# A two-layer graph-attention kernel: joined first loads, idle TensorE products from their own tile, and short tail operations moved between engines

### What is the reference?

```python
h = jnp.maximum(_layernorm(x, axis=-1), 0.0)          # eps 1e-5
for l in range(2):
    m_left = jnp.einsum('bsh,oh->bso', h, W_left[l])
    m_right = jnp.einsum('bsh,oh->bso', h, W_right[l])
    u_left = jnp.einsum('bih,bjh->bij', h, m_left) / temper      # temper = sqrt(384)
    u_right = jnp.einsum('bih,bjh->bij', h, m_right) / temper
    u = u_left * adj_tri + u_left * diag_mask + u_right * jnp.swapaxes(adj_tri, 1, 2)
    delta_exp_u = jnp.exp(u) * adj
    attention = delta_exp_u / (jnp.sum(delta_exp_u, axis=2, keepdims=True) + 1e-10)
    h_lin = jnp.einsum('bsh,oh->bso', h, W_lin[l]) + b_lin[l]
    ctx = jnp.matmul(attention, h_lin)
    h = relu((ctx - mean(ctx)) / (std(ctx, ddof=1) + 1e-3) * ln_a[l] + ln_b[l])
return x + h
```

### What was edited?

The host now gives an extra input, `first_tiles`, that holds for each of 128 partitions W_lin block 0, the first tile of x, and W_lin blocks 1 and 2 side by side. One DMA loads block 0 and tile 0 together, then comes tile 1, then one DMA with blocks 1 and 2, then tiles 2 and 3. The other weights are laid out by the host so that a partition's row is contiguous. The idle products use an own tile of zeros that VectorE sets, and there are 10 at the start instead of 9. The high part of block 0 is copied by VectorE, not by ScalarE. At the end the epsilon terms of graphs 2 and 3 go from VectorE to ScalarE, the sums of the denominators go from VectorE to GpSimd, graph 3's shift stays in its PSUM bank, and the store of graph 2 is issued by ScalarE's queue.

```diff
-    WARM = 9
+    WARM = 10
...
-        w_raw = sb("w_raw", [128, RAWS, CH, H])
+        front = sb("front", [128, GROUP + RAWS * CH, H])
+        w_raw = front[:, 0:RAWS * CH, :].rearrange("p (r c) h -> p r c h", c=CH)
...
-            load_x0(0)
+            at = RAWS * CH - 1
+            sp.dma_start(front[:, at:at + 2, :], first_tiles[0][:, 0:2]).then_inc(x0_loaded[0], 16)
             load_x0(1)
-            load_lin0(0)
-            load_lin0(1)
+            sp.dma_start(front[:, at - 2:at, :], first_tiles[0][:, 2:2 + CH - 1]).then_inc(lin0_loaded, 16)
             load_x0(2)
-            load_lin0(2)
             load_x0(3)
...
-                pe.wait_ge(const_ready, 1)
+                pe.wait_ge(warm_ready, 1)
                 for _ in range(products):
-                    pe.matmul(bank[:, 3, 0:128], ident[:, :], ident[:, :], start=True, stop=True)
+                    pe.matmul(bank[:, 3, 0:128], warm_tile[:, :], warm_tile[:, :], start=True, stop=True)
...
+            def first_linear_high():
+                c = 0
+                dve.wait_ge(x0_loaded[0], 16)
+                dve.tensor_copy(w[HI][:, 0, LIN, c], w_raw[:, RAWS - 1, (c - 1) % CH]).then_inc(lin0_hi[c], 1)
...
+            dve.memset(warm_tile[:, :], 0.0).then_inc(warm_ready, 1)
             x_statistics(0, 0)
...
             x_normalise(1)
+            first_linear_high()
             x_turn(0, 0)
...
             x_turn(0, 0)
-            first_linear_weight(0)
             x_turn(0, 1)
...
+            def last_epsilon(b):
+
+                act.wait_ge(const_base, 7)
+                act.wait_ge(context_mm, GROUP * LAST + b + 1)
+                act.activation(c_eps[:, b:b + 1], context_bank(LAST, b)[:, H:H + 1], ACT.Identity, scale=EPS_LN,
+                               bias=eps_last[:, 0:1]).then_inc(last_eps, 1)
...
             context_square(LAST, 2)
+            last_epsilon(2)
             context_square(LAST, 3)
+            last_epsilon(3)
             rectify(LAST, 2)
+            act.wait_ge(out_done_pool, 1)
+            act.dma_start(out_g[1][:, 2:3], z[1][:, 2:3, :]).then_inc(out_stored, 16)
...
             def scale(t, b):
                 dve.wait_ge(ctx_square, GROUP * group_of(t) + b + 1)
+                if t == LAST and b >= 2:
+                    dve.wait_ge(last_eps, b - 1)
...
+            def last_denominator(b):
+
+                pool.wait_ge(ctx_std, TURNS + b)
+                pool.wait_ge(last_eps, b - 1)
+                pool.tensor_tensor(c_den[:, b:b + 1], c_root[:, group_of(LAST), b:b + 1], c_eps[:, b:b + 1],
+                                   ALU.add).then_inc(last_den, 1)
```

More of the change, by code:

```diff
@@ L3, with adj_gnn_kernel @@
 from contextlib import ExitStack
-def adj_gnn_kernel(nc, x, adj, adj_turned, W_left, W_right, W_lin_turned, b_lin, ln_a, ln_b, out):
+def adj_gnn_kernel(nc, x, first_tiles, adj, adj_turned, W_left, W_right, W_lin_turned, b_lin, ln_a, ln_b, out):
     f32 = mybir.dt.float32
@@ L74, in adj_gnn_kernel @@
         tri = sb("tri", [128, 128])
+        warm_tile = sb("warm_tile", [128, 128])
         lower = sb("lower", [128, 128])
@@ L77, in adj_gnn_kernel @@
         eps_col = sb("eps_col", [128, 1])
+        eps_last = sb("eps_last", [128, 1])
         table_touch = sb("table_touch", [128, 2])
-        x_in = [sb(f"x_in{g}", [128, GROUP, H]) for g in range(GROUPS)]
+        x_second = sb("x_second", [128, GROUP, H])
         adj_in = sb("adj_in", [128, GROUPS, GROUP, 128])
@@ L119, in adj_gnn_kernel, with x_rows, x_row @@
         TURN_BANK = 7
+        def x_rows(g, first, end):
+            at = (RAWS * CH if g == 0 else 0) + first
+            return (front, x_second)[g][:, at:at + end - first, :]
+        def x_row(g, b):
+            return x_rows(g, b, b + 1)[:, 0, :]
         def project_bank(k, first=0, end=GROUP):
@@ L159, in adj_gnn_kernel @@
         x1_loaded = sems("x1_loaded", GROUP)
-        lin0_loaded = sems("lin0_loaded", CH)
+        lin0_loaded = sem("lin0_loaded")
         raw_loaded = sems("raw_loaded", len(WEIGHTS))
@@ L170, in adj_gnn_kernel @@
         weight_lo = sems("weight_lo", len(WEIGHTS))
+        lin0_hi = sems("lin0_hi", CH)
         lin0_lo = sems("lin0_lo", CH)
+        warm_ready = sem("warm_ready")
         const_base = sem("const_base")
@@ L204, in adj_gnn_kernel @@
         ctx_eps = sem("ctx_eps")
+        last_eps = sem("last_eps")
+        last_den = sem("last_den")
         ctx_std = sem("ctx_std")
@@ L238, in adj_gnn_kernel @@
         ROWS = 16 * 3
-        OUT_PARTS = ((out_done, 1, 0, 0, 2), (out_done, 2, 0, 2, 4), (out_done, 4, 1, 0, 2), (out_done_pool, 1, 1, 2, 3),
-                     (out_done, 5, 1, 3, 4))
+        OUT_PARTS = ((out_done, 1, 0, 0, 2), (out_done, 2, 0, 2, 4), (out_done, 4, 1, 0, 2), (out_done, 5, 1, 3, 4))
+        STORES = len(OUT_PARTS) + 1
         @block.sync
@@ L247, in load_raw @@
                 layer, m = WEIGHTS[n]
-                sp.dma_start(w_raw[:, n % RAWS], (W_left, W_right, W_lin_turned)[m][layer].rearrange(
-                    "(c p) h -> p c h", p=128)).then_inc(raw_loaded[n], 16)
+                sp.dma_start(w_raw[:, (n + RAWS - 1) % RAWS], (W_left, W_right, W_lin_turned)[m][layer]).then_inc(raw_loaded[n], 16)
             def load_x0(b):
-                sp.dma_start(x_in[0][:, b, :], x_g[0][:, b]).then_inc(x0_loaded[b], 16)
+                sp.dma_start(x_row(0, b), x_g[0][:, b]).then_inc(x0_loaded[b], 16)
             def load_adj(g):
@@ L256, in load_adj @@
                 sp.dma_start(adj_in[:, g], adj_g[g]).then_inc(adj_loaded[g], 16)
-            def load_lin0(c):
-                sp.dma_start(w_raw[:, 0, c], W_lin_turned[0][c * 128:(c + 1) * 128, :]).then_inc(lin0_loaded[c], 16)
-            load_x0(0)
+            at = RAWS * CH - 1
+            sp.dma_start(front[:, at:at + 2, :], first_tiles[0][:, 0:2]).then_inc(x0_loaded[0], 16)
             load_x0(1)
-            load_lin0(0)
-            load_lin0(1)
+            sp.dma_start(front[:, at - 2:at, :], first_tiles[0][:, 2:2 + CH - 1]).then_inc(lin0_loaded, 16)
             load_x0(2)
-            load_lin0(2)
             load_x0(3)
@@ L271, in _ @@
             for b in range(GROUP):
-                sp.dma_start(x_in[1][:, b, :], x_g[1][:, b]).then_inc(x1_loaded[b], 16)
+                sp.dma_start(x_row(1, b), x_g[1][:, b]).then_inc(x1_loaded[b], 16)
                 if b == 1:
@@ L293, in _ @@
                 sp.dma_start(out_g[g][:, first:end], z[g][:, first:end, :]).then_inc(out_stored, 16)
-            sp.wait_ge(out_stored, 16 * len(OUT_PARTS))
+            sp.wait_ge(out_stored, 16 * STORES)
         @block.tensor
@@ L367, in last_bias @@
                 pe.wait_ge(project_lo, blocks_done(LAST, 3, 2))
-                pe.wait_ge(const_base, 6)
+                pe.wait_ge(const_base, 7)
                 pe.wait_ge(bias_hi, 1)
@@ L413, in product @@
                                      w[ws][:, 0, LIN, c, :], start=start, stop=stop)
-                pe.wait_ge(weight_hi[0], 1)
+                pe.wait_ge(lin0_hi[0], 1)
                 wait_hT(0, HI, 0)
@@ L424, in first_linears @@
                     product(b, HI, LO, 0)
-                pe.wait_ge(weight_hi[0], 2)
+                pe.wait_ge(lin0_hi[1], 1)
                 product(0, HI, HI, 1)
@@ L434, in first_linears @@
                     product(b, HI, LO, 1)
-                pe.wait_ge(weight_hi[0], 3)
+                pe.wait_ge(lin0_hi[2], 1)
                 for b in range(2):
@@ L512, in _ @@
             warm(WARM)
+            pe.wait_ge(const_ready, 1)
             x_turn(0, 0)
@@ L577, in weight @@
                     for c in range(CH):
-                        act.activation(w[HI][:, layer, m, c], w_raw[:, n % RAWS, c], ACT.Identity,
+                        act.activation(w[HI][:, layer, m, c], w_raw[:, (n + RAWS - 1) % RAWS, c], ACT.Identity,
                                        bias=w_neg[:, c:c + 1]).then_inc(weight_hi[n], 1)
                     return
-                act.activation(w[HI][:, layer, m], w_raw[:, n % RAWS], ACT.Copy).then_inc(weight_hi[n], 1)
+                act.activation(w[HI][:, layer, m], w_raw[:, (n + RAWS - 1) % RAWS], ACT.Copy).then_inc(weight_hi[n], 1)
             def first_linear_weight(c):
-                act.wait_ge(lin0_loaded[c], 16)
-                act.activation(w[HI][:, 0, LIN, c], w_raw[:, 0, c], ACT.Copy).then_inc(weight_hi[0], 1)
+                act.wait_ge(lin0_loaded, 16)
+                act.activation(w[HI][:, 0, LIN, c], w_raw[:, RAWS - 1, (c - 1) % CH], ACT.Copy).then_inc(lin0_hi[c], 1)
             def x_turn(g, b):
@@ L609, in x_normalise @@
                 act.wait_ge(x_shifted, b // 2 + 1)
-                act.activation(z[1][:, b, :], x_in[1][:, b, :], ACT.Identity, bias=x_shift[:, b:b + 1],
+                act.activation(z[1][:, b, :], x_row(1, b), ACT.Identity, bias=x_shift[:, b:b + 1],
                                scale=x_rstd[:, 1, b:b + 1]).then_inc(x_normed, 1)
@@ L770, in weight @@
```

(62 more changed lines are left out.)

### What did one profiled run look like?

The page is one execution under the profiler, slowest core; times in us unless marked ns, Lnnn a source line. Parts: engine busy times, 40 slices in busy tenths (PEclk is TensorE's granted clock), DMA queues, the critical chain, the costliest instruction groups (busy, mean ns, idle before and its releaser), DMA issues.

```text
span 122.7 us, 1891 instructions; the slowest of 8 cores (121.9 to 122.7 us)
## 1 busy us (share of the span) xinstructions
PE 115.0 (94%) x680; PEld 104.5 (85%) x680; DVE 93.8 (76%) x226; ACT 62.6 (51%) x130; POOL 9.1 (7%) x24
## 2 busy tenths in 40 slices
PE   4999999999999999999999999999999999999900
PEld 4988888878988888999988888999999999999700
DVE  0767588989686869775799999645969989687891
ACT  4154548496665615756435656637475214732630
POOL 5012000000000030000000020000002200020060
PEclk9999999999999999999999999999999999999995
DMA  3999968999600000000000000000000030300023
GB/s 112 169 255 303 304 141 222 99 137 279 237 18 0 5 0 0 0 0 0 0 5 0 0 0 0 0 0 5 0 0 3 0 128 5 128 0 0 18 110 128
DMA packets 8184, 8.63 MB, mean 70 GB/s; under 512 B 1264, under 2 KB 8176, under 8 KB 8176
## 3 DMA queue, kind: packets, MB, share of 16 engines
q1 hardware_dynamic: 8176, 8.52, 27.1%
HBM read 6.95 MB, written 1.57 MB: 69 GB/s over the span
## 4 chain that ended last, share of the span: by engine, by line
PE 90%; DVE 3%; ACT 2%; issue 1%; POOL 1%; POOLq 0%
PE bank L360 41%; PE bank L404 17%; PE bank L449 14%; PE bank L508 6%; PE bank L302 4%; PE bank L412 3%; PE bank L310 3%; PE bank L327 2%; DVE z L977 1%; ACT e_full L652 1%; DVE u_sum L894 0%; DVE em_full L901 0%; ACT hT_full L646 0%; DVE z L987 0%; POOL c_root L1197 0%
## 5 line engine op out<-in xcount | busy, mean ns | idle before, releaser
L360 PE MATMUL bank<-hT,w 128*128 128x512 f32 (+1 forms) x270 | 53.7, 351 | 0.0
L360 PEld LDWEIGHTS bank<-hT,w 128*128 128x128 f32 x270 | 43.3, 188 | 6.3
L404 PE MATMUL bank<-w,hT 128*128 128x384 f32 x126 | 24.8, 344 | 0.0
L626 ACT ACTIVATE nT<-bank 128x512 fp32r<-128x512 f32 (+1 forms) x30 | 15.1, 509 | 15.8 <-PE bank L360 15.8
L404 PEld LDWEIGHTS bank<-w,hT 128*128 128x128 f32 x126 | 21.6, 188 | 0.5 <-ACT hT L589 0.5
L851 DVE TENSOR_TENSOR nT<-bank,nT 128x512 fp32r<-128x512 f32 (+1 forms) x30 | 17.2, 581 | 4.2 <-ACT nT L626 3.9
L449 PE MATMUL bank<-nT,hT 128*128 128x256 f32 x144 | 18.9, 285 | 0.0
L449 PEld LDWEIGHTS bank<-nT,hT 128*128 128x128 f32 x144 | 18.2, 191 | 0.4 <-DVE nT L851 0.2
L632 ACT ACTIVATE h_lin<-lin_full 128x384 fp32r<-128x384 f32 x15 | 7.8, 525 | 8.5 <-DVE lin_full L857 8.3
L508 PE MATMUL bank<-h_lin,expT 128*128 128x386 f32 (+1 forms) x48 | 10.2, 342 | 0.2 <-ACT h_lin L637 0.2
L857 DVE TENSOR_TENSOR lin_full<-bank,bias_row 128x384 f32<-128x384 f32 x15 | 8.2, 552 | 2.0 <-PE bank L404 2.0
(11 more groups left out here) (77 smaller groups left out, 118.9 us busy)
## 6 DMA issues: line engine op xcount, KB each, us to landing
x_in<-in_x_dram SPq DMA_DIRECT2D x8, 192.0 KB, 7.4
w_raw<-in_L_gnn_W_left_dram SPq DMA_DIRECT2D x2, 576.0 KB, 9.4
w_raw<-in_L_gnn_W_right_dram SPq DMA_DIRECT2D x2, 576.0 KB, 10.5
out_dram<-z SPq DMA_DIRECT2D x3, 384.0 KB, 2.7
w_raw<-_L_gnn_W_lin_turned_dram SPq DMA_DIRECT2D x3, 192.0 KB, 5.0
w_raw<-_L_gnn_W_lin_turned_dram SPq DMA_DIRECT2D x1, 576.0 KB, 13.0
adjT<-in_adj_turned_dram SPq DMA_DIRECT2D x2, 256.0 KB, 7.9
adj_in<-in_adj_dram SPq DMA_DIRECT2D x2, 256.0 KB, 7.9
```

The costliest lines, as they stand in the source:

```text
L360: mm = pe.matmul(project_bank(k, first, end), w[ws][:, layer, m, o, c * 128:(c + 1) * 128], hT[g][hs][:, o, first * S:end * S], start=(i = ...
L404: mm = pe.matmul(linear_bank(t, b)[:, 0:H], hT[g][hs][:, c, b * S:(b + 1) * S], w[ws][:, layer, LIN, c, :], start=(i == 0 and not own_bias ...
L626: act.activation(nT[HI][:, c, first:end, m, :], project_bank(k, first, end).rearrange("p (b i) -> p b i", i=S), ACT.Copy).then_inc(project ...
```

### What were the times without the change?

| what | before |
|---|---|
| time, median of 3 runs | 124.33 us (124.33 to 125.44) |
| profiled execution, its own time | 124.44 us |
| its span, slowest core (all cores) | 122.7 us (121.9 to 122.7) |
| busy share of the span: PE, DVE, ACT, POOL | 94%, 76%, 51%, 7% |
| share of the chain that ended last: PE, DVE, ACT | 90%, 3%, 2% |
| first memset of the program on GpSimd (eps_col) | starts at 0.80 us |
| first DMA issue (two tiles of x) | starts at 0.81 us |
| DMA from 2 to 3 us | 283 GB/s |
| transpose of tile 0 of x on PE | starts at 5.69 us |
| ScalarE's copy of tile 0's transpose | starts at 6.63 us |
| transpose of tile 1 of x on PE (three instructions) | starts at 7.03 us (weight load) |
| last busy VectorE instruction (residual) | 119.52 to 120.08 us |

### What did the forecast say?

TensorE carries 90% of the chain that ended last, its real work untouched; only the start (to about 14 us) and tail (after 116 us) can move. 124.33 - 0.25 - 0.15 is about 123.9 us, range 123.2 to 124.6.

### Faster or slower?

Run time went up by 0.54%.

The changed kernel took 125.40 us (median of 22 runs, 124.3 to 127.02), the kernel before 124.56 us in 22 runs beside it (124.28 to 125.44). The ratio is 1.0054, 95% interval 1.0035 to 1.0073: slower by half a per cent, where I had forecast 123.9 us. Slow runs are left out of every ratio and of every count of core spans in this text; of these 22 that is the one of 127.02 us, over 1.5% above the fastest. The profiled execution took 125.12 us, with a span of 123.4 us on its slowest core.

The account below looks back on a forecast made before the run.

Parts of the forecast that it names:

- The idle products end near 5.7 us: Start, TensorE: released near 1.05 us, twenty idle instructions end near 5.7 us, so tile 0's transpose finds TensorE free.
- 0.4 us of delay for tile 0: Start: tile 0, landing with a W_lin block, comes 0.4 us later; normalising ends near 6.0 us.
- the added 0.7 us: Start, joined load: another 192 KB at 283 GB/s takes 0.7 us, with tile 1 already moving beside it.
- The engine speeds up after about 5.4 us of products, and that moment comes 0.55 us earlier: Start, TensorE: the middle four idle products take 0.45 us instead of 0.85; net 0.2 us gained at tile 1's transpose.
- Net 0.2 to 0.3 us gained at the start: Start, to about 14 us: 0.2 to 0.3 us gained, entered in the sum as 0.25.
- The fewer waits for weights: Start, from tile 1's transpose to 14 us: fewer waits for weights, counted within the start's 0.2 to 0.3 us.
- Net 0.1 to 0.2 us gained in the tail: Tail, after 116 us: 0.2 us go without VectorE's denominator, graph 2 may lose 0.1; entered as 0.15.
- the start value: Whole kernel: the kernel before was taken at 124.33 us, from which the gains were subtracted.
- The slower side: Joined 384 KB transfer 0.8 us later, earlier clock returns nothing, GpSimd handovers cost tail 0.2: 125.1 us; slower by over 1%: 0.04.

Follow-up runs that it names:

- the first three experiments: Changed kernel with 13 idle products, not 10: ratio 1.002; changed kernel with tile 0 loaded alone first: 1.0002; kernel before with 7 idle products, not 9: 1.007.

### Why was the prediction wrong?

**The main cause.** Joining W_lin's first block to the first tile of x made the tile late. VectorE could start on it at 4.36 us in the mean of the eight profiled cores instead of 3.60 (4.14 to 4.67, against 3.26 to 3.87). With the first tile loaded alone again, and nothing but the loads changed, the kernel took 124.60 us instead of 125.40 (ratio to the kernel before 1.0002, 0.9978 to 1.0027, against 1.0054, 1.0035 to 1.0073), and the mean core span fell from 122.88 to 122.30 us.

The lateness works in two ways. It moves the start of every core. And TensorE, whose idle products ended at 5.02 to 5.76 us, then had nothing to do until 6.28 to 6.82 us. In the profiled execution the six cores that had reached the fast pace before this hole kept it; of the two that had not, one was fast behind it and one stayed slow until about 9.4 us. On the slow core the first projection started at 17.14 us, on the other seven at 15.76 to 16.31 us. After the change 42 of 168 core spans lay over 123.2 us, in a group of their own, and 15 of 21 runs had at least one such core; those runs took 125.55 us in the median, the other six 124.30 to 124.92 us. Before, it was 2 of 200 spans.

That a hole alone can do this is shown: the kernel before with two idle products fewer, nothing loaded differently, took 125.39 us (ratio 1.007, 1.0041 to 1.01) with 24 of 80 spans over 123.2 us. The changed kernel with thirteen idle products instead of ten had no slow core in its profile and took 125.00 us (ratio 1.002, 0.9993 to 1.0048). The 0.4 us between the two is what the pace seems to be worth, but the intervals overlap, and 9 of its 80 spans still lay over 123.2 us, so a late tile can bring a core there without the slow pace.

**Point by point.**

- "The idle products end near 5.7 us": right at the upper end. Twenty instructions from 1.12 us took 3.90 to 4.64 us.
- "0.4 us of delay for tile 0": the first term that failed. I took nearly half of the added 0.7 us as hidden, because tile 1 was moving beside tile 0 anyway. It was 0.76 us in the mean, close to the 0.7 us that 192 KB take at 283 GB/s. The transpose came at 6.63 us on the slowest core, not near 6.0.
- "The engine speeds up after about 5.4 us of products, and that moment comes 0.55 us earlier": the step that failed outright. I read one core of one execution as a fixed delay, and read it short: that core was slow until 7.44 us, 5.8 us after its first product. The same twenty instructions sped up at different points on different cores. The Trainium skill, "TensorE: Matmul & The Clock Gate", section on the HAM clock gate in Part 1, states that the activity windows of the gate, which sets TensorE's clock, run free of the kernel, so that the moment depends on where the first matmul falls in them; the 3.90 to 4.64 us agree with it. Neither did I ask what a hole does ahead of that moment: the core with 0.88 us of idleness reached the fast pace only at 9.4 us, while one with 0.85 us had it at 6.61 us. The idle instructions took 0.21 us before and 0.11 us after the step, a factor of two, which fits the levels of 1.2 and 2.4 GHz; the granted clock in the profile's windows reads 1.00 in both, so here the pace has to be read from durations.
- "Net 0.2 to 0.3 us gained at the start": the first projection came 0.5 us later in the mean of the profiled cores (16.13 us against 15.64), and 1.06 us later than the latest core of before on the one that set the time. The fewer waits for weights that this term counted on show no gain: from the idle pair behind tile 1's transpose to the first projection it is 8.35 us in the mean, against 8.33 before. The early idle products alone, on the old loads, left the time as it was (ratio 0.9995, 0.9973 to 1.0017).
- "Net 0.1 to 0.2 us gained in the tail": the first part was right, 0.19 us from TensorE's end to VectorE's end. It was given back behind VectorE's end, where the stretch grew from 2.4 to 2.7 us to 2.7 to 3.0 us, also in the run with the tail alone. Graph 2's store did not share in the 0.19 us: it waits for GpSimd's residual and left 0.14 to 0.15 us ahead of VectorE's end instead of 0.38 to 0.39. So the two last stores left 0.17 us apart instead of some 0.4, and graph 3's took 2.3 to 2.6 us from issue to landing, where the last two took 1.9 to 2.2 us in the median of each core before. Whether being so close or the second queue makes it slower was not separated.
- The gain that was not in my sum: TensorE's long middle got 0.44 us shorter on every core, because a new 4-byte buffer moves the later ones. Four unused bytes in the kernel before gave the same 0.44 us, and a ratio of 0.9941 (0.9912 to 0.9971). Without this the change would have lost more. On the other side 0.2 us of the miss lay in the start value: the kernel before takes 124.56 us in 22 runs, not the 124.33 of three.
- The slower side was named (a joined transfer that lands 0.8 us later, 125.1 us), with the right landing time; the chance and the range gave it too little, since I treated the landing as a shift and the speed-up as certain.

An estimate by core spans: the mean over all compared runs is 122.88 us after the change and 122.43 us for the kernel before (in the runs beside the first three experiments). Of the 0.45 us, the middle gave back 0.44 and the tail cost about 0.1 (0.29 behind VectorE less 0.16 ahead of it, the run with the tail alone against the one with four unused bytes), so the start cost about 0.8 us. The upper group of spans, a quarter of them, lies 1.1 us above the lower one (means of 123.7 and 122.6 us): up to some 0.3 us of the 0.8 are the slow pace, and the rest is the lateness. The slowest of eight went from 122.8 to 123.7 us in the median, twice as much as the mean, because one core out of eight is enough.

The joined transfer was not all loss. With the tile alone in front, ScalarE waited for the next blocks of W_lin on five of eight cores, and the kernel stayed at 124.60 us (ratio 1.0002), where the kernel before with the new tail alone took 124.27 us (0.9976, 0.9961 to 0.9992).

What stays open: how much of the start's 0.8 us each half holds on the same landing times (in the run with thirteen products the tile landed later still, 4.66 us in the mean), why one of two cores that were slow before the hole came out of it fast, and why four bytes matter to TensorE.

### What carries over to other kernels?

Idle products that raise TensorE's pace should reach to the first real matmul on every core, with margin for the latest landing: a hole of under 1 us, ahead of the speed-up, cost one profiled core 1 us here, about a quarter of all core spans were that long, and with eight cores that set the time of 15 runs in 21. Be wary of adding to the transfer that everything waits for (192 KB more cost 0.76 us), and look at all cores rather than the shown one: their spread said more than any mean. When a tuned kernel gains or loses a few tenths after an edit, see whether buffers moved, by a run that adds only the bytes.

### What was not expected of the hardware?

- The pace after equal holes differed: of two cores of the changed kernel that had both been slow through all twenty idle instructions (4.63 and 4.64 us), 0.88 us of idleness left one slow until about 9.4 us, 0.85 us left the other fast, in the same execution.
- A core that had sped up lost its pace after 1.90 us of idleness (0.52 us for the transposes at 6.90 us, then 0.86 us in the timeline for four idle instructions that take 0.61 at the fast pace, and 0.85 us for the next transposes instead of 0.49), while one with 1.81 us kept it. The two are cores of different kernels.
- Moving buffers by 4 bytes shortened a matmul with 384 columns from 342 to 339 ns and one with 512 from 399 to 398 ns in the mean, 0.44 us over the kernel's middle; a new buffer of 512 bytes (the tile of zeros) did nothing of the kind (94.89 to 94.92 us on seven cores).
